# Order of POOL's additions and gathers, order of loads, issuer of stores and warming matmuls in a recommendation kernel

**Profiler page.** The page is one execution under the profiler, slowest core; times in us unless marked ns, Lnnn a source line. Parts: engine busy times, 40 slices in busy tenths (PEclk is TensorE's granted clock), DMA queues, the critical chain, the costliest instruction groups (busy, mean ns, idle before and its releaser), DMA issues.

```text
span 655.4 us, 8535 instructions
## 1 busy us (share of the span) xinstructions
PE 597.9 (91%) x3090; PEld 254.3 (39%) x3090; DVE 588.3 (90%) x289; ACT 330.2 (50%) x579; POOL 440.7 (67%) x354
## 2 busy tenths in 40 slices
PE   7866985999999999999899999989999999999998
PEld 7733331333333433333333333333333333333443
DVE  5579895999999999999999999999999999999820
ACT  0325525555555545565555435555566555553512
POOL 6778558888888888888888888888950734120310
PEclk9999897999999999999999999999999999999999
DMA  8687483438443834466443744375434744000000
GB/s 299 162 270 265 124 308 99 139 77 276 128 127 98 253 117 137 133 167 222 135 147 79 244 133 119 100 237 151 146 129 106 265 137 142 5 1 0 2 1 0
DMA packets 49197, 93.05 MB, mean 142 GB/s; under 512 B 12881, under 2 KB 35873, under 8 KB 40834
## 3 DMA queue, kind: packets, MB, share of 16 engines
q1 hardware_dynamic: 40834, 90.22, 41.7%
q0 software_dynamic: 7584, 1.96, 3.4%
q10 hardware_dynamic: 736, 0.31, 0.2%
HBM read 82.75 MB, written 9.70 MB: 141 GB/s over the span
## 4 chain that ended last, share of the span: by engine, by line
DVE 45%; PE 16%; issue 14%; POOL 13%; DMA 6%; SPq 3%; ACT 1%; ACTq 0%; DVEq 0%; POOLq 0%
DVE z L678 43%; POOL rows L409 9%; PE acc_l L806 8%; DMA wheel<-lines 3%; POOL z L464 2%; SPq L289 2%; POOL zacc L424 2%; PE acc_l L791 2%; PE acc_l L817 1%; DMA ids_sb<-ids 1%; DMA xb<-pack 1%; PE xk L769 1%; DVE rows L652 1%; SPq L333 1%; DVE z L642 1%
## 5 line engine op out<-in xcount | busy, mean ns | idle before, releaser
L678 DVE TENSOR_TENSOR z<-xb,xk 128x2048 f32<-128x2048 f32 x256 | 564.6, 2278 | 28.1 <-PE acc_l L806 11.1
L806 PE MATMUL acc_l<-z,w_sb 128*64 128x512 f32 x1920 | 440.5, 600 | 32.6 <-DVE z L678 32.6
L409 POOL DMA_INDIRECT rows<-tbl,ids_sb x224 | 215.7, 963 | 65.1 <-issue 64.4
L806 PEld LDWEIGHTS acc_l<-z,w_sb 128*64 128x64 f32 x1920 | 149.7, 137 | 278.0 <-issue 277.1
L464 POOL TENSOR_TENSOR z<-x,xb 128x2048 f32<-128x2048 f32 x29 | 132.2, 4557 | 57.5 <-DMA xb<-wheel 47.0
L529 ACT ACTIVATE xk<-r 32x512 f32<-32x512 f32 x256 | 151.6, 592 | 15.2 <-DVE z L678 11.5
L511 ACT ACTIVATE r<-acc_l 64x256 f32<-64x256 f32 x72 | 27.3, 379 | 194.3 <-PE acc_l L791 141.3
L791 PE MATMUL acc_l<-z,w_sb 128*64 128x256 f32 (+1 forms) x640 | 87.4, 384 | 12.5 <-POOL z L464 7.8
L525 ACT ACTIVATE xk<-r 64x512 f32<-64x512 f32 x128 | 76.2, 596 | 6.1 <-DVE z L678 3.6
L791 PEld LDWEIGHTS acc_l<-z,w_sb 128*64 128x64 f32 (+1 forms) x640 | 48.1, 135 | 74.5 <-issue 62.2
L424 POOL TENSOR_TENSOR zacc<-zacc,r 128x512 f32<-128x512 f32 (+1 forms) x32 | 41.1, 1285 | 46.6 <-ACT r L515 31.5
(11 more groups left out here) (60 smaller groups left out, 126.0 us busy)
## 6 DMA issues: line engine op xcount, KB each, us to landing
xb<-wheel SPq DMA_DIRECT2D x64, 1024.0 KB, 5.2
x<-wheel SPq DMA_DIRECT2D x124, 64.0 KB
rows<-tbl,ids_sb POOLq DMA_INDIRECT x237
wheel<-lines SPq DMA_DIRECT2D x14, 160.0 KB, 3.1
wheel<-lines SPq DMA_DIRECT2D x7, 256.0 KB, 2.4
wheel<-lines SPq DMA_DIRECT2D x7, 224.0 KB, 3.1
wheel<-lines SPq DMA_DIRECT2D x7, 192.0 KB, 3.4
xb<-pack SPq DMA_DIRECT2D x1, 1152.0 KB
```

What stands on the lines that cost most here:

```text
L409: pool.indirect_dma_start(out=rows[:, tile % 2, n, :], out_offset=None, in_=tables[n], in_offset=bass.IndirectOffsetOnAxis(ap=ids_sb[:, n: ...
L678: nc.vector.tensor_tensor(z[:, n, g % 2, :, :], xb[:, s, v0:v0 + GROUP, :], xk[n][:, u, :].unsqueeze(1).broadcast_to([P128, GROUP, COLS]), ...
L806: last = nc.tensor.matmul(acc[bank][HID * n:HID * (n + 1), :], weights[n][:, k, :], z[:, n, g % 2, v, :], start=k == 0, stop=k == 2 * MT - 1)
```

**Timings so far.**

| | before |
|---|---|
| time, median of 3 | 657.42 us (655.33 to 658.46) |
| profiled execution, its own time | 657.23 us |
| its span | 655.4 us |
| VectorE (DVE) busy | 588.3 us (90%) |
| TensorE (PE) busy | 597.9 us (91%) |
| POOL busy | 440.7 us (67%) |
| ScalarE (ACT) busy | 330.2 us (50%) |
| the 256 products of VectorE (L678) | 564.6 us, 2278 ns each |
| the 224 gathers of POOL (L409) | 215.7 us, 963 ns each |

**Reference program.**

```python
B, M, D = 1024, 32, 16
e = stack([tbl_f[ids[:, f]] for f in range(32)], axis=1)   # B x 32 x 16
x0 = xk = e
for W in (W0, W1, W2):                                     # each (32, hk_1, 64), hk_1 = 32, 64, 64
    xk = relu(einsum('bmd,bhd,mhk->bkd', x0, xk, W))
    outs.append(sum(xk, axis=2))
h = concatenate([concatenate(outs, axis=1), dense_ctx], axis=1)   # B x 208
h = maximum(h @ W_top1 + b_top1, 0)
h = maximum(h @ W_top2 + b_top2, 0)
y = h @ W_top3
```

**Change tried.** POOL's additions move in front of its gathers; the number of gathers becomes 12 in the first step, 8 in most, and 9 in four (it was 8 in four steps and 9 in all later ones). `x4` is loaded ahead of `xb` for pairs 3 and 4 as well, as it was for pairs from 5 on. ScalarE issues four of the eight pieces of tile 1's stores, and SyncE the others. Ten matmuls on the identity, whose result is not used, are put at the head of step 5 of TensorE.

```diff
--- before.py
+++ after.py
@@ -67,12 +67,12 @@
 PICKED = 19
 
 
-WARM_START, WARM_PICKED, WARM_LAYER2 = 16, 20, 20
+WARM_START, WARM_PICKED, WARM_LAYER2, WARM_BOTH = 16, 20, 20, 10
 
 TOWER1_IN_STEP = {PAIRS + 1: {3: 0}, PAIRS + 2: {1: 1}, PAIRS + 3: {3: 2}, PAIRS + 4: {1: 3}}
 HALF = BATCH // 2
 H1_PAIR = 27
-SECOND_DONE = 7
+GATHERS = {DVE_PAIRS: TPC + 4} | {t: TPC + 1 for t in range(2 * PPT - 1, 3 * PPT - 1)}
 
 
 def field_order(sizes):
@@ -343,7 +343,7 @@
                     for t in (PPT * (tile - 1) - 2, PPT * (tile - 1) - 1):
                         wait_x4(sp, t)
                 sp.wait_ge(lines_ready, tile + 1)
-                for piece in PIECES:
+                for piece in PIECES[0:STORES:2] if tile == 1 else PIECES:
                     store_piece(sp, tile % 2, first_pair, PPT, piece).then_inc(wheel_stored[tile % 2], 16)
 
             def wait_stored(tile):
@@ -357,14 +357,12 @@
                     store_lines(tile)
                     wait_stored(tile)
                 if 1 < t < PAIRS:
-                    if t >= SLOTS:
+                    if t >= DVE_PAIRS:
                         load_x4(t)
                     load_xb(t, 0)
                     if t < DVE_PAIRS:
                         load_x4(t)
                     load_xb(t, 1)
-                    if DVE_PAIRS <= t < SLOTS:
-                        load_x4(t)
                 if t > 1:
                     load_ids_ahead(t)
 
@@ -464,14 +462,14 @@
                     pool.tensor_tensor(z1[:, slot, 0:L1_FULL, :],
                                        x4[:, slot, :].unsqueeze(1).broadcast_to([P128, L1_FULL, COLS]),
                                        xb[:, s, 0:L1_FULL, :], ALU.mult).then_inc(z1_ready, 1)
-                if t >= DVE_PAIRS:
-                    early, late = min(t, SECOND_DONE) - DVE_PAIRS, max(t - SECOND_DONE, 0)
-                    gather(TPC if t < SECOND_DONE else TPC + 1, 2 * FIELDS + TPC * early + (TPC + 1) * late)
                 for n in range(2):
                     lag = 4 + 2 * n
                     i, jj = tile + (j - lag) // PPT, (j - lag) % PPT
                     if not isinstance(i, int) or 0 <= i < TILES:
                         dim_sum(n, i, jj)
+                if t >= DVE_PAIRS:
+                    gather(GATHERS.get(t, TPC),
+                           2 * FIELDS + sum(GATHERS.get(before, TPC) for before in range(DVE_PAIRS, t)))
 
             gather(FIELDS, FIELDS)
             steps(step, first=1)
@@ -548,6 +546,10 @@
                 if turn_in(p):
                     sort_rows(turn_in(p))
                     copy_lines(turn_in(p))
+                if turn_in(p) == 1:
+                    act.wait_ge(lines_ready, 2)
+                    for piece in PIECES[1:STORES:2]:
+                        store_piece(act, 1, 0, PPT, piece).then_inc(wheel_stored[1], 16)
                 if in_range(t1):
                     relu(0, tile + (j - 2) // PPT, (j - 2) % PPT, l1_done, t1 + 1, acc1, True)
                     spread(0, t1, (j - 2) % PPT, 0)
@@ -833,6 +835,8 @@
                 if in_range(p - 3) or in_range(p - 5):
                     wait(pe, r_ready[1], min(p - 4, PAIRS) if isinstance(p, int) else p - 4)
                     wait(pe, r_ready[2], p - 6)
+                if p == PPT + 1:
+                    keep_warm(WARM_BOTH, acc[j % 2])
                 for g in range(GROUPS):
 
                     if p < 2 * PPT:
```

**Predicted.** From about 125 us VectorE was taken to bound the kernel, so gains could come only before that: 657.4 - 7.4 (hole) - 2.2 (matmul waits) + 0.7 (given back) = 648.5 us, between 645.0 and 652.5.

**After the run.** Faster: a run takes 1.6% less time than it did.

The changed kernel took 646.60 us (median of 4, 644.91 to 648.68) against 657.91 us before (median of 4, 655.33 to 658.46): ratio 0.9836, 95% interval 0.9804 to 0.9869. The profiled execution took 646.36 us, its span is 644.5 us (655.4 before).

A forecast was written before the change was run, and what follows sets the result against it.

The forecast's parts named there:

- a wait that POOL's new order closes: VectorE's 7.47 us wait before 105.79 us: with POOL's addition ahead of eight gathers, the hole closes, winning 7.4 us.
- and nothing changes: Behind the tile 2 boundary: POOL has fewer gathers a step, with no effect on the time.
- Given back: Tile 2's last rows released ScalarE at 135.23 us; steps move about 9 us earlier, gathers by less: 0.7 us lost.
- Loading x4 first: Brings pair 4's data forward, but POOL is still busy with twelve gathers, so it adds nothing of its own.
- Splitting the stores: Brings pair 4's data forward with the x4 loads, but adds nothing of its own while POOL is busy gathering.
- The warming matmuls: Ten fit into TensorE's 2.95 us idle time; the following 16 matmuls take about 3.7 us, not 5.35: about 1.1 us.
- The second 1.1 us: One more of VectorE's waits for matmuls, following the hole itself, counted as about 1.1 us won.

**Why the kernel became faster, and for another reason than forecast.**

The forecast was 648.5 us, 8.9 us below the 657.4 us that it counted from; the time is 646.6 us, 11.3 us below the 657.9 us measured before. The direction and the range held, but the account of the gain did not: the forecast put 7.4 us on a wait that POOL's new order closes, and nothing on the gather counts. The order turned out to be worth 1.3 us at most and the counts 6 to 7.5 us; that the number came close all the same is luck.

In what follows a step is eight products of VectorE and what the other engines do for them; a hole is a stretch in which VectorE waits. The profiles are of eight kernels: before, changed, and six with parts of the change.

**The main cause is the gather counts.** With everything else of the change in place and only the counts put back, the kernel took 653.2 us, 0.9950 of the kernel before instead of 0.9836: 6.6 us of the 11.3 are gone. The counts alone on the kernel before gave 653.0 us against 656.9. From VectorE's step 5 to its last groups of products, 537.5 us before and 527.8 after, the counts were worth 6.1 to 7.5 us in the three pairs of profiles that differ in them alone. They act in two places:

- *Late.* The forecast said that from about 125 us on VectorE alone sets the time, and that there POOL has fewer gathers a step "and nothing changes". That step failed. A gather takes POOL 0.95 us and 0.30 us pass before the next, so nine are 11.3 us. With the products (4.56 us) and, by turns, one addition of 1.3 us or two and two smaller ones, POOL's steps take 17.0 and 19.5 us: 36.5 us for two, where VectorE needs 35.25 us for its sixteen products. So POOL falls back by 1.3 us every two steps, and from 288 us on TensorE waits for its products in every second step: 7.8 us in five waits. VectorE's two steps take 36.5 us as well, and 5.6 of its 11.1 us of waits for matmuls lie there. With eight gathers two steps of POOL take 34.05 us, and in the changed kernel these waits end at 248 us with 2.5 us in three. The stretch from step 9 on went from 455.2 to 450.7 us. POOL's share on the page, 67%, hides this, as it is an average with the nearly empty last fifth; between 200 and 400 us POOL is busy 85% of the time, and the gaps of 0.30 us between gathers fill most of the rest. With additions in front of the gathers and nine gathers this stretch was also shorter, 453.1 to 453.3 us, but there VectorE had reached step 9 later against POOL's chain, 29.6 us before POOL's products of pair 9 instead of 31.3, which is about as much. With the new counts the order did not help there: 449.0 to 449.1 us with the additions behind, 449.5 to 450.7 in front.
- *Early.* Twelve gathers in POOL's first step instead of eight fill part of a stretch of 10.55 us in which it stood idle until pair 4's data were there. Without them, and with the rest of the change in place, tile 2's rows come later and VectorE waits 7.11 us before step 9.

**The hole of 7.47 us before step 7 closed, but that alone buys nothing.** The forecast put 7.4 us on it as if what follows moved with it. With the order alone the hole fell to 1.03 us and the kernel took 657.5 us against 656.1: VectorE waited 8.18 us two steps later for the rows of tile 2, which POOL had gathered no earlier. Behind that, with nine gathers a step, POOL's chain sets the end: VectorE's last groups began 510.1 to 511.2 us after POOL's products of pair 4 in all three profiles with such counts, with the hole and without. With the whole change but the order the hole was 5.29 us, and the time 647.6 us against 646.6, a difference that lies within the spread of the runs. A hole in the engine that sets the time can be slack for another engine; to close it pays only as far as the other can keep up. Here the other was POOL.

**Given back: 0.7 us forecast, about 3.3 us measured.** VectorE's lead over the kernel before was 9.8 us at the start of step 8 and 6.4 at step 9. The forecast named the rows of tile 2; the wait that ended last in step 8 was for POOL's products of pair 6 (2.26 us of TensorE, 2.97 of VectorE), and both hang on the same chain of POOL. When two more of its gathers were put into its idle stretch (14, 7, 7 in its first three steps instead of 12, 8, 8), that wait vanished and the kernel took 643.7 us, 0.9791 of the kernel before instead of 0.9836.

**Loading x4 first: nothing forecast, about 2.4 us of POOL's time.** In the four profiles without it, pair 4's products start 8.9 to 10.4 us after the first of its loads is issued (mean 9.6); in the four with it, 6.6 to 8.3 us (mean 7.2). In the kernels before and after themselves it is 8.9 and 8.3 us, only 0.6 us apart. The forecast took POOL to be held by its twelve gathers; they end at 82.3 us, before the data, and its products start at 84.8. The hole shows it too: 8.44 us with the counts alone, 5.29 us with loads, stores and warming matmuls as well. Without loads, stores and warming matmuls, but with both of POOL's changes, the kernel took 649.4 us, 0.9899 of the kernel before instead of 0.9836. From step 5 to the last groups the three were worth 2.25 to 3.65 us together, and 3.55 and 3.65 us in the two pairs of profiles that took the same 18.70 us from step 5 to 6 with and without warming. That points at the loads, but none of the three was run by itself.

**Splitting the stores bought no time.** From the first store to the first load it took 7.0 to 7.2 us in the four profiles with all eight stores on SyncE, and 7.2 to 7.7 us in the four with half of them on ScalarE, though the issue itself took 4.8 to 5.1 us in the first four and 2.9 to 4.2 us in the others. The Trainium skill, "DMA: Bandwidth & Descriptors", section "Issuing engines are not separate DMA queues", says that transfers of all engines run on the same 16 DMA engines and that spreading them saves only issue time. The traces agree: the issue became shorter and the data came no earlier.

**The warming matmuls: 1.1 us forecast, 1.5 us where they act.** From the start of step 5 to that of step 6 it took 20.17 us before and 18.70 us after, and 18.70 in all four profiles with them. But two of the four profiles without them had 18.70 us too (see the last section), so their worth on average is less than one profile pair shows. The slow clock costs POOL's chain too: tile 1's stores are issued 11.2 us after the start of step 5 in the two profiles with 20.17 us, and 9.5 us after it in the six others. The second 1.1 us, for the wait behind the hole, came as 0.65 us between steps 7 and 8: the wait of 1.11 us went, but the one before step 8 grew from 0.48 to 1.03 us.

**The start.** 1.2 us of the 10.9 by which the profiled span fell lie before step 5. Its start ranges from 59.3 to 62.4 us over the eight profiles, with x4 ahead (59.3 to 62.0) as without (60.1 to 62.4), so this part is not shown to come from the change.

**What to carry to other kernels.**

Before you count the closing of a hole as won, follow every engine that worked through it to the next place where they meet: what the slowest of them needs to be done by then bounds the gain. Judge an engine's slack by its step in the steady stretch, gaps between its instructions included, and not by its share of the whole span. Work of a busy engine belongs into its own idle stretches: two gathers moved there shortened POOL's chain by 2.4 us, and the kernel took 643.7 us instead of 646.6.

**What the runs showed of the hardware.**

The clock granted to TensorE near 67 us differs between executions of kernels whose instructions up to there are the same for it. The timeline rows of the kernel with both of POOL's changes, and the table by stretch for it from 65 to 70 us (busy time and count of each engine, granted clock, DMA share, GB/s):

```profile
64.70 5.35 PE L806 MATMUL acc_l<-z,w_sb 128*64 128x512 f32 x16 [2.96 <-DVE z L678]
...
65.00:70.00 5.00, 5.00 (x17) 1.56 (x13) 3.95 (x2) 3.07 (x6) 4.23 (x4) 0.66 0.03 3
```

The same of the kernel with the order alone, where TensorE was idle as long:

```profile
64.83 3.65 PE L806 MATMUL acc_l<-z,w_sb 128*64 128x512 f32 x16 [2.95 <-DVE z L678]
...
65.00:70.00 5.00, 4.85 (x24) 1.87 (x23) 5.00 (x3) 3.79 (x7) 4.54 (x3) 1.00 0.01 3
```

After the same idle time of 2.95 us the 16 matmuls took 5.35 us in one (granted clock 0.66 over the stretch, so part of it at 1.2 GHz instead of 2.4) and 3.65 us in the other; of the four profiles without warming matmuls, two had the slow clock. The Trainium skill, "TensorE: Matmul & The Clock Gate", Part 1, says that the windows in which the activity is judged run freely and are not reset by the kernel's start; by that rule the same pause can be caught or missed, which agrees with the two outcomes here. The changed kernel, whose ten warming matmuls stand in that pause, had the full clock:

```profile
60.88 2.50 PE L778 MATMUL acc_l<-ident 128*128 128x128 f32 x20
63.90 3.65 PE L808 MATMUL acc_l<-z,w_sb 128*64 128x512 f32 x16 [0.53 <-DVE z L680]
```

POOL's gathers were a steady cost: of the 224 in each of the eight profiles all but three took 0.94 to 0.99 us (the three 1.05 to 2.99 us, all before step 5), with 0.30 us between most that followed each other, so that four of them are 5 us.
